# Inverse roots of the patch tiles and of the query-key norms by a power on GpSimd

### What does this kernel compute?

```python
def rmsnorm(x):                       # RMS_EPS = finfo(float32).eps
    return x * jax.lax.rsqrt(jnp.mean(x * x, axis=-1, keepdims=True) + RMS_EPS)

# tokeniser: patches of 16x16x3 = 768 values, 36 of them per image
y = (patches - mu) * jax.lax.rsqrt(var + EPS) * ln1_g + ln1_b
y = jnp.einsum('bnd,de->bne', y, Wp) + bp
h = layernorm(y, ln2_g, ln2_b)
h = jnp.concatenate([h, txt], axis=1)          # 36 + 77 = 113 tokens of 256

# differential attention, on _layernorm(h)
q = (x @ Wq.T).reshape(B, T, 2 * H, hd)        # 16 heads of 16
k = (x @ Wk.T).reshape(B, T, 2 * H, hd)
v = (x @ Wv.T).reshape(B, T, H, 2 * hd)
q = apply_rotary(rmsnorm(q), cos, sin)
k = apply_rotary(rmsnorm(k), cos, sin)
attn = softmax(causal(q @ k.T / sqrt(hd)))
attn = attn[:, :, 0] - lam * attn[:, :, 1]
out = layernorm(attn @ v) * (1.0 - LAMBDA_INIT)
h = h + out @ Wproj.T

# feed-forward, on _layernorm(h); activations and weights are rounded to
# FP4 in blocks of 16
h = h + fp4_linear(silu(fp4_linear(x, w_gate)) * fp4_linear(x, w_up), w_down)
```

### What was edited?

The guesses on ScalarE (patch_log, patch_guess, qk_log, qk_guess) and the Newton steps on VectorE (patch_check, patch_root, qk_check, qk_check_again, qk_root) go: 12 instructions on ScalarE and 16 on VectorE. In their place GpSimd raises the variance to the power -0.5, one instruction for each of the 6 tiles, against a constant tile of -0.5. The two patch roots stand ahead of the first weight quotients in GpSimd's order, each query-key root ahead of the sines of its sequence. The other roots (tokens, input norms, attention output, residual) stay as they were.

```diff
+        minus_half = sb("minus_half", [P, 2 * SH])
...
+            def exponents():
+                pool.memset(minus_half[:], -0.5).then_inc(on.exponent_set, 1)
+                pool.wait_ge(on.exponent_set, 1)
+
+            def root(dst, src):
+                return pool.tensor_tensor(dst, src, minus_half[0:dst.shape[0], 0:dst.shape[1]], ALU.pow)
+
+            def patch_root(i):
+                pool.wait_ge(on.patch_eps_added, i + 1)
+                root(px_rstd[i][0:PR], px_eps[i][0:PR]).then_inc(on.patch_rooted, 1)
+
+            def qk_root(s):
+                pool.wait_ge(on.qk_sums, s + 1)
+                root(qm_rstd[s][0:T], qk_var[s][0:T]).then_inc(on.qk_rooted, 1)
...
-            def patch_check(i):
-                dve.wait_ge(on.patch_eps_added, i + 1)
-                dve.wait_ge(on.patch_guessed, i + 1)
-                dve.tensor_scalar(px_check[i][0:PR], px_eps[i][0:PR], px_guess[i][0:PR], px_guess[i][0:PR],
-                                  ALU.mult, ALU.mult).then_inc(on.patch_checked, 1)
-
-            def patch_root(i):
-                dve.wait_ge(on.patch_checked, i + 1)
-                newton(dve, px_rstd[i][0:PR], px_check[i][0:PR], px_guess[i][0:PR]).then_inc(on.patch_rooted, 1)
...
-            def qk_check(s):
-                dve.wait_ge(on.qk_guessed, s + 1)
-                dve.tensor_tensor(qm_half[s][0:T], qk_var[s][0:T], qm_guess[s][0:T], ALU.mult).then_inc(on.qk_checked, 1)
-
-            def qk_check_again(s):
-                dve.wait_ge(on.qk_checked, 2 * s + 1)
-                dve.tensor_tensor(qm_check[s][0:T], qm_half[s][0:T], qm_guess[s][0:T], ALU.mult).then_inc(on.qk_checked, 1)
-
-            def qk_root(s):
-                dve.wait_ge(on.qk_checked, 2 * s + 2)
-                newton(dve, qm_rstd[s][0:T], qm_check[s][0:T], qm_guess[s][0:T]).then_inc(on.qk_rooted, 1)
...
         def gpsimd_program(pool, s):
-            s.constants(); s.w_quotients(0); s.w_quotients(1); s.w_dequantise(0); s.w_quotients(2); s.w_quotients(3)
-            s.w_dequantise(1); s.w_quotients(4); s.sines(0); s.cosines(0); s.sines(1); s.cosines(1)
-            s.w_dequantise(2); s.w_quotients(5); s.w_quotients(6); s.sines(2); s.w_quotients(7); s.cosines(2)
-            s.sines(3); s.cosines(3); s.w_dequantise(3); s.w_dequantise(4); s.w_dequantise(5); s.w_dequantise(6)
+            s.exponents(); s.constants(); s.patch_root(0); s.patch_root(1); s.w_quotients(0); s.w_quotients(1); s.w_dequantise(0); s.w_quotients(2); s.w_quotients(3)
+            s.w_dequantise(1); s.w_quotients(4); s.qk_root(0); s.sines(0); s.cosines(0); s.qk_root(1); s.sines(1); s.cosines(1)
+            s.w_dequantise(2); s.w_quotients(5); s.w_quotients(6); s.qk_root(2); s.sines(2); s.w_quotients(7); s.cosines(2)
+            s.qk_root(3); s.sines(3); s.cosines(3); s.w_dequantise(3); s.w_dequantise(4); s.w_dequantise(5); s.w_dequantise(6)
```

More of the change, by code:

```diff
@@ L176, in early_fusion @@
         sq = sb("sq", [P, 2 * SH, HD + 1])
-        qk_var, qm_log, qm_guess, qm_half, qm_check, qm_rstd = (
-            each(f"qk_{n}", [P, 2 * SH]) for n in ("var", "log", "guess", "half", "check", "rstd"))
+        qk_var, qm_rstd = (each(f"qk_{n}", [P, 2 * SH]) for n in ("var", "rstd"))
         qkn, qkc, qks, qkr = (pair(f"rope_{n}", [P, 2 * D]) for n in "ncsr")
@@ L195, in early_fusion @@
         px_st, px_mean, px_used = sb("px_st", [P, 2, 6]), pair("px_mean", [P, 2]), pair("px_used", [P, PD], BF16)
-        px_bias, px_eps, px_log, px_guess, px_check, px_rstd = (
-            pair(f"px_{n}", [P, 1]) for n in ("bias", "eps", "log", "guess", "check", "rstd"))
+        px_bias, px_eps, px_rstd = (pair(f"px_{n}", [P, 1]) for n in ("bias", "eps", "rstd"))
         p_t = sb("p_t", [P, KP, PT * PR + 1])
@@ L235, in early_fusion @@
                  "hidden_made h_amaxed h_shorted h_scaled h_inverted h_quoted h_magnified h_summed h_coded h_dequantised "
[L236 to L239, removed]
+                 "h_padded ht_made ht_high ht_low down_made out_made stored patch_biased ln_biased out_biased "
+                 "exponent_set patch_rooted patch_eps_added token_logged token_guessed token_checked "
+                 "token_rooted token_eps_added ln_logged ln_guessed ln_checked ln_rooted ln_eps_added "
+                 "qk_rooted z_logged z_guessed z_checked z_rooted out_logged out_guessed out_checked out_rooted "
                  "out_eps_added ")
@@ L834, in patch_square, with token_log @@
                                accum_out=px_mean[1][0:PR, 1:2]).then_inc(patch_moments_made[1], 1)
-            def patch_log(i):
+            def token_log(i):
                 if i == 0:
                     act.wait_ge(on.constants_set, 1)
[L839 to L846, removed]
                 act.wait_ge(on.token_aggr, i + 1)
@@ L860, in ln_guess @@
                 act.activation(in_guess[s][0:T], in_log[s][0:T], ACT.Exp, scale=-0.5).then_inc(on.ln_guessed, 1)
[L862 to L868, removed]
             def z_log(s):
@@ L1241, in vector_program @@
             s.patch_sums(); s.fixed_columns(); s.patch_moments(); s.patch_epsilon(0); s.patch_epsilon(1)
-            s.w_maxima(0); s.w_maxima(1); s.patch_check(0); s.patch_root(0); s.patch_bias(0); s.lambda_products()
-            s.w_scales(0); s.patch_check(1); s.patch_root(1); s.patch_bias(1); s.lambda_dots(); s.w_inverse(0)
+            s.w_maxima(0); s.w_maxima(1); s.patch_bias(0); s.lambda_products()
+            s.w_scales(0); s.patch_bias(1); s.lambda_dots(); s.w_inverse(0)
             s.w_maxima(2); s.patch_gain(0); s.patch_gain(1); s.w_maxima(3); s.w_maxima(4); s.w_scales(1)
@@ L1250, in vector_program @@
             s.token_check(1); s.ln_check(1); s.token_root(1); s.ln_root(1); s.qk_sums(0); s.token_shift(1)
-            s.ln_bias(1); s.qk_check(0); s.qk_check_again(0); s.qk_root(0); s.scale_qk(0); s.ln_sums(2)
+            s.ln_bias(1); s.scale_qk(0); s.ln_sums(2)
             s.ln_moments(2); s.ln_epsilon(2); s.token_shift_all(1); s.w_low(0); s.ln_check(2); s.ln_root(2)
-            s.ln_bias(2); s.w_round(2); s.rope_sum(0); s.qk_sums(1); s.w_round(3); s.ln_sums(3); s.qk_check(1)
-            s.qk_check_again(1); s.ln_moments(3); s.qk_root(1); s.ln_epsilon(3); s.scale_qk(1); s.w_maxima(5)
+            s.ln_bias(2); s.w_round(2); s.rope_sum(0); s.qk_sums(1); s.w_round(3); s.ln_sums(3);
+            s.ln_moments(3); s.ln_epsilon(3); s.scale_qk(1); s.w_maxima(5)
             s.ln_check(3); s.ln_root(3); s.ln_bias(3); s.w_maxima(6); s.lambda_sum(); s.w_maxima(7); s.w_scales(2)
[L1256 to L1259, removed]
+            s.rope_sum(1); s.w_codes(2); s.w_inverse(2); s.qk_sums(2); s.w_codes(3);
+            s.scale_qk(2); s.inverse_sums(0); s.ratios(0); s.w_low(1)
+            s.mix_product(0); s.mix_sum(0); s.rope_sum(2); s.qk_sums(3); s.w_round(4);
+            s.z_sums(0); s.scale_qk(3); s.w_round(5); s.w_round(6); s.z_check(0)
             s.z_check_again(0); s.w_codes(4); s.z_root(0); s.o_apply(0); s.inverse_sums(1); s.ratios(1)
@@ L1283, in scalar_program @@
         def scalar_program(act, s):
-            s.patch_mean(); s.patch_square(); act.preload_act_table_set("natural_log_exp_and_others"); s.patch_log(0)
-            s.patch_guess(0); s.patch_log(1); s.patch_guess(1); s.patch_norm(0); s.patch_norm(1); s.w_magnitude(0)
+            s.patch_mean(); s.patch_square(); act.preload_act_table_set("natural_log_exp_and_others");
+            s.patch_norm(0); s.patch_norm(1); s.w_magnitude(0)
             s.w_magnitude(1); s.wv_copy(); s.token_log(0); s.token_guess(0); s.ln_log(0); s.ln_guess(0); s.x_norm(0)
             s.projection_copy(); s.lambda_exp(); s.x_copy(0); s.token_log(1); s.w_magnitude(2); s.token_guess(1)
-            s.ln_log(1); s.ln_guess(1); s.squares(0); s.qk_log(0); s.qk_guess(0); s.x_norm(1); s.w_high(0)
+            s.ln_log(1); s.ln_guess(1); s.squares(0); s.x_norm(1); s.w_high(0)
             s.ln_log(2); s.x_copy(1); s.ln_guess(2); s.w_magnitude(3); s.w_magnitude(4); s.x_norm(2); s.v_stage(0)
-            s.squares(1); s.k_copy(0); s.q_blocks(0); s.qk_log(1); s.qk_guess(1); s.x_copy(2); s.ln_log(3)
+            s.squares(1); s.k_copy(0); s.q_blocks(0); s.x_copy(2); s.ln_log(3)
             s.ln_guess(3); s.v_stage(1); s.x_norm(3); s.exps(0, 1); s.exps(0, 0); s.squares(2); s.k_copy(1)
-            s.q_blocks(1); s.qk_log(2); s.qk_guess(2); s.ot_copy(0); s.x_copy(3); s.w_magnitude(5); s.w_magnitude(6)
-            s.w_high(1); s.exps(1, 1); s.w_magnitude(7); s.z_square(0); s.squares(3); s.qk_log(3); s.qk_guess(3)
+            s.q_blocks(1); s.ot_copy(0); s.x_copy(3); s.w_magnitude(5); s.w_magnitude(6)
+            s.w_high(1); s.exps(1, 1); s.w_magnitude(7); s.z_square(0); s.squares(3);
             s.exps(1, 0); s.k_copy(2); s.q_blocks(2); s.z_log(0); s.v_stage(2); s.z_guess(0); s.ot_copy(1)
```

### What does the profiler show before the change?

The page is one execution under the profiler, slowest core; times in us unless marked ns, Lnnn a source line. Parts: engine busy times, 40 slices in busy tenths (PEclk is TensorE's granted clock), DMA queues, the critical chain, the costliest instruction groups (busy, mean ns, idle before and its releaser), DMA issues. The chain is left out here.

```text
span 139.6 us, 1831 instructions; the slowest of 8 cores (137.8 to 139.6 us)
## 1 busy us (share of the span) xinstructions
PE 96.9 (69%) x550; PEld 65.2 (47%) x550; DVE 101.3 (73%) x267; ACT 64.2 (46%) x155; POOL 49.4 (35%) x60
## 2 busy tenths in 40 slices
PE   0258129958489769688099989689999958879000
PEld 0018029613344425254066765347777648767000
DVE  0565093589995999779987799997789899972000
ACT  3825500137274678664074898458453622510000
POOL 6003403008660249618813014111354753450000
PEclk9999999999856999999757999999999999999955
DMA  3999995000000000000000000000000000000000
GB/s 106 201 244 151 256 310 206 0 8 5 0 0 15 2 0 0 0 0 0 0 5 0 2 0 5 2 0 0 0 0 0 0 2 5 19 24 24 24 24 19
DMA packets 4986, 5.79 MB, mean 41 GB/s; under 512 B 544, under 2 KB 4192, under 8 KB 4976
## 3 DMA queue, kind: packets, MB, share of 16 engines
q1 hardware_dynamic: 4976, 5.68, 15.6%
HBM read 5.14 MB, written 0.46 MB: 40 GB/s over the span
## 5 line engine op out<-in xcount | busy, mean ns | idle before, releaser
L1056 PE MATMUL bank<-idle 128*128 128x512 bf16 x48 | 13.0, 411 | 7.1 <-DVE idle L453 6.2
L396 POOL TENSOR_TENSOR wn<-wf,w_scale 128x512 f32<-128x512 f32 (+2 forms) x8 | 9.2, 1150 | 20.9 <-DVE wf L656 20.9
L391 POOL TENSOR_TENSOR wn<-wf,w_inv 128x512 f32<-128x512 f32 (+2 forms) x8 | 9.9, 1259 | 17.2 <-DVE w_inv L647 17.2
L1099 PE MATMUL bank<-wqk_sb,x_t 128*113 128x512 f32 x16 | 9.6, 730 | 2.6 <-DVE rope_n L685 2.0
L418 POOL TENSOR_TENSOR rope_s<-rope_n,columns 113x256 f32<-113x256 f32 x8 | 6.3, 808 | 12.4 <-DVE rope_n L685 12.4
L1056 PEld LDWEIGHTS bank<-idle 128*128 128x128 bf16 x48 | 4.7, 103 | 12.0 <-DVE idle L453 6.2
L633 DVE TENSOR_REDUCE w_amax<-wf 128x32 f32<-128x512 f32 (+2 forms) x8 | 5.4, 696 | 5.8 <-DMA wf<-in_wgu 4.8
L1022 PE MATMUL bank<-wgu_hi,fx_hi 128*113 128x512 f32 (+1 forms) x24 | 9.5, 396 | 0.0
L1022 PE MATMUL bank<-wgu_lo,fx_hi 128*113 128x512 f32 (+1 forms) x24 | 9.0, 376 | 0.0
L1022 PE MATMUL bank<-wgu_hi,fx_lo 128*113 128x512 f32 (+1 forms) x24 | 9.0, 376 | 0.0
L1041 PE MATMUL bank<-p_t,wp_sb 128*128 128x145 f32 x24 | 5.1, 396 | 5.6 <-DMA wp_sb<-in_wp 5.6
(11 more groups left out here) (179 smaller groups left out, 274.0 us busy)
## 6 DMA issues: line engine op xcount, KB each, us to landing
wf<-in_wgu SPq DMA_DIRECT2D x1, 768.0 KB, 13.2
wp_sb<-in_wp SPq DMA_DIRECT2D x2, 384.0 KB, 11.6
wf<-in_wdown SPq DMA_DIRECT2D x1, 704.0 KB, 6.8
wf<-in_wgu SPq DMA_DIRECT2D x1, 640.0 KB, 10.5
wqk_sb<-in_wqk_t SPq DMA_DIRECT2D x1, 512.0 KB, 7.5
out<-res SPq DMA_DIRECT2D x4, 113.0 KB
px<-in_patches SPq DMA_DIRECT2D x2, 216.0 KB
hx<-in_txt SPq DMA_DIRECT2D x4, 77.0 KB
```

The costliest lines, as they stand in the source:

```text
L391: pool.tensor_tensor(blocks(wn[:, pieces[n]], BLK), blocks(wf[:, pieces[n]], BLK), spread(w_inv[:, piece_blocks(n)], BLK), ALU.mult).then_ ...
L396: pool.tensor_tensor(blocks(wn[:, pieces[n]], BLK), blocks(wf[:, pieces[n]], BLK), spread(w_scale[:, piece_blocks(n)], BLK), ALU.mult).the ...
L1056: pe.matmul(warm_ps, idle_16[:, 0:P], idle_16[:], start=True, stop=True)
L1099: mm = pe.matmul(qk_ps, x_t[s % 2][:, c, :], wqk_sb[:, c, :], start=(c == 0), stop=(c == KD - 1))
```

### How long did it take before?

| | |
|---|---|
| time, median of 3 runs | 141.25 us (141.09 to 142.27) |
| span of the profiled execution, slowest core | 139.6 us (cores 137.8 to 139.6) |
| TensorE busy | 96.9 us, 69% |
| VectorE busy | 101.3 us, 73%, 267 instructions |
| ScalarE busy | 64.2 us, 46%, 155 instructions |
| GpSimd busy | 49.4 us, 35%, 60 instructions |

### Did it help?

Slower: a run takes 14.3% more time than it did.

| | before | after |
|---|---|---|
| time, median | 141.34 us (141.09 to 142.27, 4 runs) | 161.48 us (160.75 to 161.97, 4 runs) |
| span of the profiled execution, slowest core | 139.6 us | 159.6 us |
| TensorE busy | 96.9 us | 102.1 us |
| VectorE busy | 101.3 us | 96.9 us |
| ScalarE busy | 64.2 us | 61.8 us |

The kernel became slower by 14.3%: the ratio is 1.143, with a 95% interval of 1.1367 to 1.1493, which is 20.1 us. Ratios in this document leave out the runs in which one half of the chip was slower than the other at a lower clock; medians take in all runs. VectorE is relieved of 4.4 us and ScalarE of 2.4 us; GpSimd has 22.8 us more.

What follows compares the result with a forecast made beforehand. The prediction held VectorE busiest around the query-key roots (11.46 of 13 us) and patch savings worthless behind the weight wait. Its sum, 0.45 + 0.1 + 0.4 - 0.6, gained about 0.35 us, giving 140.8 us, range 139.2 to 143.4.

Steps and rivals of the forecast that it cites:

- the price of the power: Query-key root on GpSimd: a power of 32 columns takes eight to ten products of 0.1 us, 0.8 to 1.0 us.
- the patch roots: Ahead of the token multiplication: about 0.4 us saved ends in its 5.58 us wait for weights and is worth nothing.
- the guesses and Newton steps of the query-key norms: Between sum and scaling: replacing them by a 0.8 us power gains 0.45 us in sequence 1, 0.1 to 0.4 in 0 and 3.
- sequence 2: Its power waits behind two weight quotients until 55.9, delaying the scaling from 56.20 to 56.8, a loss of 0.6 us.
- the strongest way to the other side: A 32-column power takes 2 us; VectorE stands still 1.1 + 0.6 + 1.8 + 0.7 us, kernel about 144.5 us.

### Why was the prediction wrong?

The prediction was 140.8 us in a range of 139.2 to 143.4, and the kernel took 161.48 us.

The main cause: one power of 32 columns on GpSimd takes 5.71 us, four of them lie on the way of the attention's norms, and VectorE, which works in order, stands still for 22.1 us ahead of the scalings that need them. With the power replaced by a product of the same tile sizes on the same engine, in the same place (its results are no roots), the kernel took 139.62 us; with the power on 16 of the 32 columns it took 151.34 us. Nothing else of the change is needed to explain the 20.1 us.

The step that failed is a term of the sum, the price of the power. It was put at eight to ten products, 0.8 to 1.0 us, with a product of 32 columns at 0.1 us, scaled down from products of 512 columns; the prediction called this its weakest step and had no row for it. The power took 5.43 to 5.81 us, 6 to 7 times the estimate. Both factors were too low. The product of 32 columns took 0.25 to 0.63 us, since its time hardly shrinks with the columns (16 columns took 0.21 us), and the power took 9 to 22 times the product of the same sequence. Ten products at their measured time would have made 2.5 to 6.3 us, so the scaling down did as much harm as the factor. By columns alone the gap is wider: 2.1 ns for one more column of a product (1.06 us for 512) and 158 ns for one of the power, some 75 times as much. With no row for an operation the range should have been laid by what happens if it is several times dearer; it ended at 143.4 us, below even the 144.5 us that was written for a power of 2 us.

The Trainium skill (GPSIMD Engine Reference, section 3.1, Elementwise — side-by-side cycle accounting) states about 2.6 cycles for an element of a two-input operation, an estimate of 2.2 ns at the 1.2 GHz of its section 1, Specifications; the trace agrees for the product, with 2.1 ns. The same section keeps it as the rule to do elementwise work on VectorE. In this case guess and Newton steps, on ScalarE and VectorE, were the faster way, 1.3 to 1.5 us a sequence in three of the four against 5.43 to 5.81 us; no run here put a power on VectorE. The 158 ns a column of the power come from the runs here.

The other steps, one by one:

- Said of the patch roots: they are worth nothing, since what they spare ends in the wait of the token multiplication for its weights. They gave no gain: with the patch powers alone the kernel took 141.89 us, 0.1 to 1.0% slower than before. That wait is still there in the changed kernel (3.85 us). Why there is a small loss instead of zero was not found.
- Said of the guesses and Newton steps of the query-key norms: they lie between the sum of squares and the scaling, and 0.1 to 0.45 us can be gained in each of three sequences by a power of 0.8 us. With a product for the power the three sequences 0, 1 and 3 gained 0.57, 0.26 and 0.60 us from the sum to the scaling, and the kernel 1.7 us. The gain was there to be had, at a price of 0.25 to 0.63 us for the root.
- Said of sequence 2: it loses, because its root stands behind two weight quotients in GpSimd's order. It did: its way from the sum to the scaling grew by 5.1 us, that of the others by 4.4 to 4.6 us, and even with the product it gained only 0.07 us.
- Said to be the strongest way to the other side: a power of 2 us, at which VectorE stands still in all four sequences. VectorE did stand still in all four, at 5.71 us. Its four terms, 1.1, 0.6, 1.8 and 0.7 us, make 145.5 us and not the 144.5 that were written; carried on to 5.71 us they give 141.25 + 4.2 + 4 x 3.71 = 160.3 us, 1.2 us short of the measured time, and to the 3.41 us of half the power and a product 151.1 us, where 151.34 was measured. So this wait was seen rightly and its size was off; that sines and cosines standing behind the power would cost time by themselves was not in it.

Where the loss arises: with the power written to a tile that nobody reads, and the scaling by Newton steps as before, the kernel still took 150.19 us. So setting the scaling free gives back 11.3 of the 20.1 us (with it the products of the next sequence, which wait for the scaling), and 8.8 us stay, because sines and cosines stand behind the power in GpSimd's order and VectorE's rotation sum waits for them: 3.22 us of idle time before it in sequence 0.

The sum in the traces of the slowest cores, before and after, closes: the four ways from the sum of squares to the scaling grow by 18.6 us; with what lies before the first and between them, the last scaling starts 18.5 us later (81.25 against 62.73). The last 1.5 us come behind it, 1.0 us of them in the attention's end, up to the low part of the first feed-forward input (32.18 against 31.17 us). TensorE's clock makes this microsecond, as the rows of the two kernels show; no run tried it by itself. Up to 13.1 us behind the last scaling VectorE's instructions start at the same distance from it in both, within 0.02 us; the next waits for TensorE and is 1.01 us late. TensorE stood idle ahead of this work in both kernels, 3.96 us before and 7.50 us after, and came out of it at 0.50 of full speed. In the kernel before the clock rose then, to 0.88 over the next two groups of products, which take 1.13 and 0.59 us; in the kernel after it was still at 0.50, and they take 1.75 and 1.00 us, 1.03 us more. Timelines of TensorE, kernel before and kernel after, each followed by two windows, of the work ahead of the two groups and of the groups themselves (the granted clock is the third number from the right):

```profile
69.59 0.64 PE L1165 MATMUL bank_a<-ident,o 113*128 113x113 f32 x2 [3.96 <-DVE o L726]
...
74.68 1.13 PE L1148 MATMUL bank<-pt,v_sb 113*32 113x226 f32 x16
75.74 0.59 PE L1122 MATMUL bank<-ident,late 113*113 113x452 bf16 x2
68.50:74.68 6.18, 5.08 (x19) 3.29 (x19) 5.43 (x14) 2.70 (x6) 1.81 (x2) 0.50 0.01 3
74.68:76.17 1.49, 1.49 (x19) 0.79 (x19) 1.36 (x5) 1.29 (x4) 0.14 (x1) 0.88 0.00 0
```

```profile
88.11 0.64 PE L1141 MATMUL bank_a<-ident,o 113*128 113x113 f32 x2 [7.50 <-DVE o L718]
...
93.19 1.75 PE L1124 MATMUL bank<-pt,v_sb 113*32 113x226 f32 x16
94.87 1.00 PE L1098 MATMUL bank<-ident,late 113*113 113x452 bf16 x2
87.00:93.19 6.19, 5.08 (x19) 3.28 (x19) 5.44 (x14) 2.71 (x6) 1.82 (x2) 0.50 0.01 3
93.19:95.67 2.48, 2.48 (x20) 1.14 (x19) 1.36 (x5) 1.58 (x4) 1.06 (x1) 0.50 0.00 0
```

### What carries over to other kernels?

An operation that replaces a chain of small steps is priced by its own row, for its own number of columns, and not by a multiple of a product: here a power cost 0.56 us for one column and 5.71 us for 32, against 1.3 to 1.5 us for the five steps in three of the four sequences. Ask also what stands behind it on its engine; here nearly half of the loss, 8.8 of 20.1 us, stayed when nobody read its output. The one place where GpSimd's power did little harm was a single column with slack behind it, and there it brought nothing either.

### What did the runs show of the hardware?

- GpSimd's power has a price by columns: 0.55 us for 72x1, 2.90 to 3.28 us for 113x16, 5.43 to 5.81 us for 113x32, by the shortest of each 156 ns a column from the first to the second and 158 ns from the second to the third. A product took 0.21 us for 113x16 and 1.06 us for 128x512.
- The same operation took longer in some sequences, by the same amount for a product and a power: in sequence 2 they took 0.25 and 5.43 us, in sequence 0 0.43 and 5.62, and in sequences 1 and 3, where GpSimd had stood idle before, 0.63 and 5.80 to 5.81. That the idle time makes the 0.4 us was not tried by itself. The rows of the product, in the kernel with the product in the power's place, and those of the power that are not shown above, in the kernel after:

```profile
36.35 0.43 POOL L436 TENSOR_TENSOR qk_rstd<-qk_var,small 113x32 f32<-113x32 f32 x1
44.12 0.63 POOL L436 TENSOR_TENSOR qk_rstd<-qk_var,small 113x32 f32<-113x32 f32 x1 [3.85 <-DVE qk_var L673]
53.78 0.25 POOL L436 TENSOR_TENSOR qk_rstd<-qk_var,small 113x32 f32<-113x32 f32 x1
59.23 0.63 POOL L436 TENSOR_TENSOR qk_rstd<-qk_var,small 113x32 f32<-113x32 f32 x1 [1.44 <-DVE qk_var L673]
```

```profile
36.95 5.62 POOL L426 TENSOR_TENSOR qk_rstd<-qk_var,minus_half 113x32 f32<-113x32 f32 x1
75.41 5.80 POOL L426 TENSOR_TENSOR qk_rstd<-qk_var,minus_half 113x32 f32<-113x32 f32 x1 [2.25 <-DVE qk_var L671]
```

- TensorE's granted clock was lower with the powers. From the first scaling to the last TensorE was busy 19.65 of 24.01 us at a clock of 0.88 before, and 25.43 of 38.64 us at 0.75 after. Not every low stretch is the powers' doing: from 36 to 49 us the kernel before too had 0.74. In the 12.25 us after the last scaling the clock was 0.53, with TensorE busy 5.39 us, all of it after 7.50 us of idle time. That is a mean of the two levels, 1.2 and 2.4 GHz (0.5 and 1.0), and so nearly all at the lower one. The mean over the span of the slowest core fell from 0.928 to 0.875, and TensorE's busy time grew from 96.9 to 102.1 us for the same 550 multiplications.

The windows from the first scaling to the last, kernel before and kernel after, and the window of the kernel after behind the last scaling:

```profile
38.72:62.73 24.01, 19.65 (x109) 10.51 (x109) 20.74 (x52) 16.14 (x43) 11.54 (x13) 0.88 0.01 3
```

```profile
42.61:81.25 38.64, 25.43 (x130) 13.46 (x130) 18.05 (x43) 16.45 (x40) 28.52 (x16) 0.75 0.01 2
81.25:93.50 12.25, 5.39 (x22) 3.49 (x26) 11.43 (x22) 2.91 (x7) 6.80 (x6) 0.53 0.01 2
```
